# Two sets of semaphores used in turn between the stages of a four-layer decoder

## What was changed

Two sets of 32 semaphore numbers are reserved once. A stage takes its semaphores from one set, the next stage from the other. The name of a semaphore now says which engine signals it (`@pe`), and that engine gives it its initial increment in its own program, with no barrier behind it. While a stage runs, SyncE clears the set of the stage after it. The clear and the barrier behind each stage are gone, and so are the blocks, clears and barriers of the loads: loads are issued by SyncE without a block, and where they are awaited each of the five engines waits for itself. Both sets are cleared at the start of the kernel, with one barrier, and at its end, with another. Two GpSimd programs get a drain at their end. The rest of the diff, left out here, adds the engines to the names.

```diff
+class SemaphoreSets:
+    SIZE = 32
+    def __init__(self, nc):
+        self.nc, self.turn = nc, 0
+        handles = [nc.alloc_semaphore(f"set{i // self.SIZE}_{i % self.SIZE}") for i in range(2 * self.SIZE)]
+        self.first = handles[0].num
...
+    def number(self, i):
+        return self.first + self.turn * self.SIZE + i
+    def clear(self, turn):
+        first = self.first + turn * self.SIZE
+        self.nc.sync.sem_clear(range(first, first + self.SIZE))
 class Stage:
     def sem(self, *names):
-        new = [self.nc.alloc_semaphore(n) for n in names]
-        self.sems += new
+        new = []
+        for name, _, engine in (n.partition("@") for n in names):
+            new.append(self.nc.alloc_semaphore(name, num=self.sets.number(len(self.sems))))
+            self.sems.append((new[-1], self.engines[engine]))
         return new if len(new) > 1 else new[0]
     def block(self):
-        engines = (self.nc.vector, self.nc.scalar, self.nc.tensor, self.nc.sync)
-        for i, s in enumerate(self.sems):
-            engines[i % len(engines)].sem_inc(s, 1)
-        self.nc.all_engine_barrier()
+        for s, engine in self.sems:
+            engine.sem_inc(s, 1)
+        self.sets.turn ^= 1
+        self.sets.clear(self.sets.turn)
         return self.nc.Block(no_gpsimd_drain=True)
     def __exit__(self, *a):
-        self.nc.clear_and_free_semaphores(self.sems)
-        self.nc.all_engine_barrier()
+        for s, _ in self.sems:
+            self.nc.release_semaphore(s)
         return self.stack.__exit__(*a)
 class Load:
     def __init__(self, k, parts):
...
-        with nc.Block(no_gpsimd_drain=True) as block:
-            @block.sync
-            def _(sp):
-                for (_, to, source), loaded in zip(parts, self.loaded):
-                    nc.sync.dma_start(to, source).then_inc(loaded, 16)
+        for (_, to, source), loaded in zip(parts, self.loaded):
+            nc.sync.dma_start(to, source).then_inc(loaded, 16)
     def finish(self):
         nc = self.k.nc
-        with nc.Block(no_gpsimd_drain=True) as block:
-            @block.sync
-            def _(sp):
-                for loaded in self.loaded:
-                    sp.wait_ge(loaded, 16)
-        nc.clear_and_free_semaphores(self.loaded)
-        nc.all_engine_barrier()
+        for eng in (nc.tensor, nc.vector, nc.scalar, nc.gpsimd, nc.sync):
+            for loaded in self.loaded:
+                eng.wait_ge(loaded, 16)
```

More of the change, by code:

```diff
@@ L32 @@
 LOWEST = -3.0e38
+class SemaphoreSets:
[4 more added lines that the diff above has]
+        self.first = handles[0].num
+        assert [h.num for h in handles] == list(range(self.first, self.first + 2 * self.SIZE))
+        for h in handles:
+            nc.release_semaphore(h)
+    def number(self, i):
+        assert i < self.SIZE
+        return self.first + self.turn * self.SIZE + i
+    def clear(self, turn):
+        first = self.first + turn * self.SIZE
+        self.nc.sync.sem_clear(range(first, first + self.SIZE))
 class Stage:
+    sets = None
     def __init__(self, nc):
         self.nc, self.stack, self.sems = nc, ExitStack(), []
+        self.engines = {"pe": nc.tensor, "act": nc.scalar, "dve": nc.vector, "pool": nc.gpsimd, "sp": nc.sync}
     def __enter__(self):
@@ L117, in layer_norm @@
     with Stage(nc) as st:
-        mean_ready, centred, squared, var_ready, logged, rstd_ready, scaled, normed = st.sem(
-            *[f"{tag}_{n}" for n in "mean_ready centred squared var_ready logged rstd_ready scaled normed".split()])
+        mean_ready, centred, squared, var_ready, logged, rstd_ready, scaled, normed = st.sem(*[f"{tag}_{n}" for n in (
+            "mean_ready@pe centred@dve squared@act var_ready@pe logged@act rstd_ready@act scaled@dve normed@dve").split()])
         sq = st.sb(f"{tag}_squares", [D, T])
@@ L224, in _ @@
                         nc.gpsimd.tensor_tensor(add_to[:, c], add_to[:, c], (dst if add is None else add)[:, c], ALU.add)
+                    pool.drain()
 class Load:
+    used = []
     def __init__(self, k, parts):
@@ L232, in __init__ @@
         self.loaded = [nc.alloc_semaphore(name + "_loaded") for name, _, _ in parts]
-        with nc.Block(no_gpsimd_drain=True) as block:
-            @block.sync
-            def _(sp):
-                for (_, to, source), loaded in zip(parts, self.loaded):
-                    nc.sync.dma_start(to, source).then_inc(loaded, 16)
+        self.used.extend(self.loaded)
+        for (_, to, source), loaded in zip(parts, self.loaded):
+            nc.sync.dma_start(to, source).then_inc(loaded, 16)
     def finish(self):
         nc = self.k.nc
-        with nc.Block(no_gpsimd_drain=True) as block:
-            @block.sync
-            def _(sp):
-                for loaded in self.loaded:
-                    sp.wait_ge(loaded, 16)
-        nc.clear_and_free_semaphores(self.loaded)
-        nc.all_engine_barrier()
+        for eng in (nc.tensor, nc.vector, nc.scalar, nc.gpsimd, nc.sync):
+            for loaded in self.loaded:
+                eng.wait_ge(loaded, 16)
 def softmax_attention(k, tag, q, sources, out_w=None, out_b=None, score_bias=None, rel=None, normed=False):
@@ L266, in softmax_attention @@
             *[f"{tag}_{n}" for n in (
-                "zeroed q_mm q_sb k_mm k_sb staged v_mm v_sb s_mm max_ready s_read centred e_ready sum_ready "
-                "r_ready p_ready t_mm pt_sb pv_mm c_read c_ready o_mm x_done offset bias_cast").split()])
+                "zeroed@pool q_mm@pe q_sb@act k_mm@pe k_sb@act staged@pool v_mm@pe v_sb@act s_mm@pe max_ready@dve s_read@dve centred@dve e_ready@act sum_ready@dve "
+                "r_ready@dve p_ready@pool t_mm@pe pt_sb@act pv_mm@pe c_read@dve c_ready@dve o_mm@pe x_done@dve offset@act bias_cast@pool").split()])
         if rel is not None:
-            rel_loaded = st.sem(tag + "_rel_loaded0", tag + "_rel_loaded1")
+            rel_loaded = st.sem(tag + "_rel_loaded0@sp", tag + "_rel_loaded1@sp")
             relb = st.sb(tag + "_rel", [128, 2, 2, H // 2 * S])
@@ L286, in softmax_attention @@
             gates = st.sb(tag + "_gates", [D, 5])
-            gate_exp, gate_step = st.sem(tag + "_gate_exp", tag + "_gate_step")
+            gate_exp, gate_step = st.sem(tag + "_gate_exp@act", tag + "_gate_step@dve")
         scores = k.ps[:, 2 * 512:6 * 512].rearrange("p (r c) -> p r c", r=NQ)[:, :, 0:NQ * S]
@@ L671, in l0_xattn @@
          sum_ready, inverted, p_ready, c_mm, x_done, mask_loaded) = st.sem(*["l0x_" + s for s in (
-             "zeroed staged q_mm k_mm v_mm q_sb k_sb v_sb s_mm mask_step raw masked max_ready s_ready e_ready "
-             "sum_ready inverted p_ready c_mm x_done mask_loaded").split()])
+             "zeroed@pool staged@pool q_mm@pe k_mm@pe v_mm@pe q_sb@act k_sb@act v_sb@act s_mm@pe mask_step@dve raw@dve masked@dve max_ready@dve s_ready@dve e_ready@act "
+             "sum_ready@dve inverted@dve p_ready@dve c_mm@pe x_done@dve mask_loaded@sp").split()])
         q = st.sb("l0x_q", [D, GW])
@@ L833, in feed_forward @@
     assert picks == list(range(len(picks))) and len(picks) % RING == 0
+    final_by = "dve" if any(with_rest) else "act"
     with Stage(nc) as st:
         h_mm, rest_mm, acted, multiplied, hidden, out_mm, out_done = st.sem(*[f"{tag}_{s}" for s in (
-            "h_mm rest_mm acted multiplied hidden out_mm out_done").split()])
+            f"h_mm@pe rest_mm@pe acted@act multiplied@dve hidden@{final_by} out_mm@pe out_done@dve").split()])
         if store is not None:
-            stored = st.sem(tag + "_stored")
+            stored = st.sem(tag + "_stored@sp")
         if picks:
-            spread_in = st.sem(*[f"{tag}_spread_in{i}" for i in range(RING)])
+            spread_in = st.sem(*[f"{tag}_spread_in{i}@sp" for i in range(RING)])
             spread = st.sb(tag + "_gates_spread", [D, RING, GW])
@@ L978, in route @@
         logits_mm, exp_in, exp_out, turned, evacuated, kept, ready, step = st.sem(
-            *[f"{tag}_{s}" for s in ("logits_mm exp_in exp_out turned evacuated kept ready step").split()])
+            *[f"{tag}_{s}" for s in ("logits_mm@pe exp_in@dve exp_out@act turned@pe evacuated@act kept@sp ready@dve step@dve").split()])
         lg = k.bank(0, NT * E).rearrange("p (t e) -> p t e", e=E)
@@ L993, in route @@
             gate_mm, up_mm, gate_sb, up_sb, hidden, down_mm, out_sb, added = st.sem(*[f"{tag}_{s}" for s in (
-                "gate_mm up_mm gate_sb up_sb hidden down_mm out_sb added").split()])
+                "gate_mm@pe up_mm@pe gate_sb@act up_sb@act hidden@pool down_mm@pe out_sb@act added@pool").split()])
             ga = st.sb(tag + "_shared_gate", [D, 2, GW])
@@ L1210, in l1_attn @@
          rd_ready, bias_ready, s_mm, a_ready, staged, v_mm, v_sb, n_mm, c_raw, c_ready, o_mm, x_done) = st.sem(*["l1a_" + n for n in (
-             "zeroed q_mm k_mm q_relu k_relu q_plus k_plus k_spread scanned dk_ready den_mm maxed "
```

(33 more changed lines are left out.)

## What the kernel has to compute

```python
x = x + _L0_attn_ref(_layernorm(x), ...)            # softmax, 16 heads, ALiBi, causal
x = x + _L0_xattn_ref(_layernorm(x), ctx, mask, ...)
x = x + _L0_ffn_ref(_layernorm(x), ...)             # one expert, layer norm behind it
x = x + _L1_attn_ref(_layernorm(x), ...)            # linear attention with running sums
x = x + _L1_xattn_ref(_layernorm(x), ctx, ctx, ...) # softmax with relative positions
x = x + _L1_ffn_ref(_layernorm(x), ...)             # 8 experts, 2 chosen
x = x + _L2_attn_ref(_layernorm(x), ...)            # exponential moving average, gated
x = x + _L2_xattn_ref(_layernorm(x), ctx, ...)      # softmax over two sources
x = x + _L2_ffn_ref(_layernorm(x), ...)             # 8 experts, 2 chosen
x = x + _L3_attn_ref(_layernorm(x), ...)            # linear attention and a feed-forward part
x = x + _L3_xattn_ref(_layernorm(x), ctx, ...)
x = x + _L3_ffn_ref(_layernorm(x), ...)             # 16 experts in 4 groups, 4 chosen, one shared
return x
```

## Where the time went without the edit

| what | value |
|---|---|
| time, median of 3 runs (lowest to highest) | 2729.7 us (2724.96 to 2731.6) |
| the profiled execution: its own time, its span | 2727.23 us, 2725.3 us |
| TensorE busy | 2222.1 us, 82% |
| VectorE busy | 1628.0 us, 60% |
| ScalarE busy | 1074.5 us, 39% |
| GpSimd busy | 414.1 us, 15% |
| mean granted TensorE clock | 0.898 of full speed |
| mean DMA rate | 43 GB/s |

### One profiled run, no edit

The page is one execution under the profiler, slowest core; times in us unless marked ns, Lnnn a source line. Parts: engine busy times, 40 slices in busy tenths (PEclk is TensorE's granted clock), DMA queues, the critical chain, the costliest instruction groups (busy, mean ns, idle before and its releaser), DMA issues. The chain is left out here.

```text
span 2725.3 us, 44103 instructions
## 1 busy us (share of the span) xinstructions
PE 2222.1 (82%) x15202; PEld 1230.2 (45%) x15202; DVE 1628.0 (60%) x2138; ACT 1074.5 (39%) x1756; POOL 414.1 (15%) x362
## 2 busy tenths in 40 slices
PE   5987977785665878876888699999777956899999
PEld 2664334433553327544666444444353354344443
DVE  3976248755993352557999445555465175655555
ACT  4754453212553353446777322222523422422222
POOL 1440020011441001003555100000001020500000
PEclk8999989897996987778999799999877977999999
DMA  4000000045335300000000021111100000033333
GB/s 183 2 2 4 0 0 1 1 151 166 101 94 63 105 20 1 0 0 2 2 2 2 1 56 50 50 50 43 53 0 0 0 0 1 8 112 107 104 106 91
DMA packets 66381, 118.24 MB, mean 43 GB/s; under 512 B 23184, under 2 KB 23184, under 8 KB 65552
## 3 DMA queue, kind: packets, MB, share of 16 engines
q1 hardware_dynamic: 66256, 116.50, 14.7%
HBM read 97.01 MB, written 19.46 MB: 43 GB/s over the span
## 5 line engine op out<-in xcount | busy, mean ns | idle before, releaser
L855 PE MATMUL banks<-h_normed,weights_experts 128*128 (+1 forms) x512 | 264.2, 598 | 10.1 <-PEq L55 10.1
L858 PE MATMUL banks<-h_normed,weights_experts 128*128 (+1 forms) x512 | 263.2, 596 | 0.0
L891 ACT ACTIVATE l2f_activated<-banks 128x512 f32<-128x512 f32 x128 | 76.4, 597 | 258.9 <-PE banks L855 258.9
L891 ACT ACTIVATE l3f_activated<-banks 128x512 f32<-128x512 f32 x128 | 76.4, 597 | 258.9 <-PE banks L855 258.9
L935 DVE TENSOR_TENSOR l2f_multiplied<-l2f_activated,banks 128x512 f32<-128x512 f32 x128 | 87.9, 687 | 148.7 <-PE banks L858 148.7
L935 DVE TENSOR_TENSOR l3f_multiplied<-l3f_activated,banks 128x512 f32<-128x512 f32 x128 | 87.9, 687 | 146.6 <-PE banks L858 146.6
L129 PE MATMUL banks<-x_residual,weights_first 128*128 128x512 f32 (+1 forms) x192 | 119.5, 735 | 51.6 <-PEq L55 51.6
L855 PEld LDWEIGHTS banks<-h_normed,weights_experts 128*128 128x128 f32 x512 | 98.1, 192 | 133.3 <-issue 133.3
L858 PEld LDWEIGHTS banks<-h_normed,weights_experts 128*128 128x128 f32 x512 | 97.9, 191 | 124.0 <-issue 124.0
L338 POOL TENSOR_TENSOR l2x_probs<-l2x_probs,l2x_small 128x1024 f32<-128x1024 f32 x64 | 121.8, 1903 | 135.4 <-DVE l2x_small L602 135.4
L864 PE MATMUL banks<-l2f_hidden,weights_experts 128*128 128x512 f32 x256 | 131.5, 595 | 5.4 <-DVE l2f_hidden L942 5.4
(11 more groups left out here) (475 smaller groups left out, 4666.0 us busy)
## 6 DMA issues: line engine op xcount, KB each, us to landing
l3f_gates_spread<-l3f_gate_rows SPq DMA_DIRECT2D x128, 256.0 KB, 3.5
relative_scores<-l1r_rows SPq DMA_DIRECT2D x64, 256.0 KB, 4.0
l1x_rel<-relative_scores SPq DMA_DIRECT2D x64, 256.0 KB, 3.8
l2f_gates_spread<-l2f_gate_rows SPq DMA_DIRECT2D x64, 256.0 KB, 3.4
l1f_gates_spread<-l1f_gate_rows SPq DMA_DIRECT2D x64, 128.0 KB, 3.0
weights_shared<-packed_shared SPq DMA_DIRECT2D x1, 4255.0 KB, 23.6
l2k_toeplitz<-l2k_rows SPq DMA_DIRECT2D x2, 2048.0 KB, 22.7
weights_experts<-packed_l3f SPq DMA_DIRECT2D x1, 3472.0 KB, 10.9
```

Of the source, the lines that this page charges most:

```text
L855: m = nc.tensor.matmul(k.bank(i % 2), w1, hg)
L858: nc.tensor.matmul(k.bank(2 + i % 2), w3, hg).then_inc(rest_mm, 1)
L891: ins = nc.scalar.activation(a[:, i % 2], k.bank(i % 2), func)
```

## On the chip

New time over old: 0.978, so faster.

The time fell from 2730.19 us to 2667.76 us, medians of four runs each: 62.4 us less, a ratio of 0.978 with a 95% interval of 0.9766 to 0.9793.

A forecast was written before the change was run, and what follows sets the result against it. Between stages, the chain from one stage's last instruction to the next's first bounds the time. Layer norms 14.4 us, other stages 21.6 and loads 4 sum to 40, taken as 38: 2692 us, between 2680 and 2710.

The forecast's parts named there:

- What an ordinary boundary was worth: Between stages, clear and barriers go: 0.9 us freed at each of 16 layer norms, 1.2 us at each of 18 others.
- the price of the loads: At the four finishes of loads, a block, a clear and a barrier go: about 1 us each, 4 us.
- I take 38, since some first instructions may be issued late: At the stage starts: late first instructions cut the summed gain from 40 us to 38.
- the throttle: On TensorE, shorter rests lower the granted clock 0.898 to 0.86: 49 us back, about 2740 us; slower by over 0.3%: 0.02.

## Review

### Why the time fell by more than the prediction said

**The main cause of the whole gain** is that engines no longer meet in barriers at the stages. With two barriers put back at each of the 34 stages, and nothing else, 56.3 of the 62.4 us were lost (6.1 us under the kernel before was left); with one put back, 41.9 were.

**What an ordinary boundary was worth: right.** The prediction read one small and one large boundary, took 0.9 us for each of 16 layer norms and 1.2 us for each of 18 other stages, 36 us, and 4 us more for awaiting four loads. Lined up stage by stage, the gaps in the two traces (from the last compute instruction of one stage to the first of the next) fell by 0.98 us at the eleven layer norms with no load ahead of them and by 1.20 us at 17 of the other stages. At the three layer norms that stand behind a finish of loads they fell by about 1 us more than that. The total other than one gap is 40.0 us. That the 1.2 us, a choice between two samples, came out to the second digit is luck. (The stage taken for the large sample has 25 semaphores, not 27; nothing hung on it.)

**The step that failed: the price of the loads, four finishes at about 1 us each, 4 us.** It looked at where loads are awaited and passed over where they are issued, and so the boundary behind one issue was counted at 1.2 us like any other. The issue of two transfers, the Toeplitz windows, stood in a block of its own behind a layer norm; SyncE needed 12.04 us for it, and the block ended in a barrier: TensorE sat idle for 16.68 us. This stood in the timeline of the kernel before; nobody had to wait for the transfers themselves there, only for the engine that issued them. After the change that gap fell from 14.55 to 0.66 us, 13.9 us, more than half of the 24 us by which the prediction was short. Runs show the cause: with that block alone put back the kernel took 2680.69 us, 15.0 of the gain lost, and with no block but one barrier in the next stage 2682.21 us, 12.7 lost. The load class changed alone, in the kernel before, brought 2.3 us, because the next stage's barrier waited for SyncE in the block's place: four engines reached it by 848.2 us, SyncE at 860.4. The two halves of the change are worth their 13 us there only together.

The Trainium skill, page "Perfetto Trace Analysis", section "DMA Instruction — HWDGE (DVE, Sync)", says that the profiled window of such an instruction runs until the descriptors have been generated and the sequencer is free for the next instruction, and leaves the movement of the data out. The trace agrees with the first: SyncE came to its next barrier only when the second issue, 11.37 us long, was over. Whether that time went to generating or to waiting, no run here shows.

**"I take 38, since some first instructions may be issued late": not needed.** The gaps other than that of the windows gave 40.0 us, as much as the whole sum, and the stages became shorter, not longer, by 2.4 us in the profiled executions.

**The way to the other side, the throttle: its sign was wrong.** The prediction feared that shorter rests would lower the granted clock from 0.898. It rose to 0.905: all four executions of the kernel after lie at 0.904 to 0.906, and 30 of the kernel before at 0.892 to 0.902. The first matmuls of layer norms ran at the full clock more often: those of the mean ahead of the loop took 840 ns after the change and 974 before, and 942 with a barrier put back in the layer norms alone. The 16 layer norms became 13.8 us shorter in all, with TensorE 15 us less busy in them. The other 18 stages were 11.4 us longer in the profile after, which is no effect of the change that these runs show: over the eight traces they took 2285.2 to 2296.6 us, in no order of the barriers, and the profile of the kernel before is the shortest. The largest part, 4.7 us, is in the cross-attention of layer 2 (`l2x`), 282.9 us at a granted clock of 0.95 before and 287.6 us at 0.92 after; in the other six runs it took 284.2 to 291.4. The row of each, kernel before and after (length, busy time and count of PE, PEld, DVE, ACT, POOL, then the granted clock, the DMA share and GB/s):

```profile
1235.80:1518.70 282.90, 228.58 (x3904) 170.48 (x3904) 254.91 (x285) 191.46 (x309) 141.31 (x97) 0.95 0.01 2
```

```profile
1193.80:1481.40 287.60, 233.50 (x3904) 174.04 (x3904) 255.00 (x285) 191.48 (x309) 141.30 (x97) 0.92 0.01 2
```

How much the clock brings in net, over many executions, stays open: one profile of each kernel shows stages that are 2.4 us shorter, and with the barrier back in the layer norms alone the 11.0 us lost lie between the 7 that its gaps would cost and the 12 expected with the clock. The Trainium skill, page "TensorE: Matmul & The Clock Gate", section "HAM oscillation — how this bites in real kernels", tells of a kernel whose waits between bursts of matmuls let the clock fall, so that the next burst starts at the lower one; the rows of the layer norms agree in kind, 974 against 840 ns.

Of the 24 us that were missed, 12.9 are thus the issue of the windows beyond the 1 us forecast for a load, 2.4 lie inside the stages, 6.2 are the distance of the two profiled executions from their medians, and 2 were taken off the sum; the other boundaries and the start gave 1 more than their 39.

### What to carry to other kernels

A barrier costs what its slowest engine still has to do, and an engine that only issues transfers counts: before pricing barriers at their own 0.4 us, look for the one behind which an engine issues for 12 us. When two barriers in a row wait for the same thing, taking one away shows nothing, so test the pair and each alone. Read a boundary from the last instruction of one stage to the first of the next on every engine, and list all boundaries, not two samples: the odd one was worth a third of all the others together (13.9 against 40.0 us).

### What the runs showed of the hardware

- Issuing a transfer can hold the issuing engine for long, and its size alone does not tell. The two issues for `l2k_toeplitz` have the same shape (2 MB each, in rows of 256 bytes), and SyncE took 0.63 us for the first and 11.37 us for the second before, 0.60 and 12.44 us after. Every other issue of SyncE in the two traces took under 1.6 us, one of 4.2 MB among them (0.90 and 1.36 us). Whether the short rows or the place behind the first issue sets this was not tried.
- A barrier of all engines costs 0.42 us at each boundary when the engines have just left another (14.4 us for 34). Behind the initial increments it costs 0.67 us in the gaps on average (22.0 us for 33): 0.46 us ahead of the layer norms, which have 8 semaphores, and 0.86 us ahead of the other stages, which have up to 27. That the longest string of increments sets this was not tried by itself.
- Of the matmuls of the mean in the layer norms, those in the loop took 592 ns in the mean in every run. Those ahead of it took 840 to 866 ns in three runs with a mean gap of 0.57 us ahead of a layer norm, 891 and 942 ns in two with 1.0 us, and 939 to 974 ns in three with 1.4 to 1.8 us; single ones took 592 ns at the full clock and 1061 ns at the lower one.
